# A two-layer graph network on one core: edge slots in halves of 64, and 15 instead of 13 blocks through the weighted dense matrix

## The chip, the cores and the metric

One core of a Trainium2 chip runs the whole program in one launch. The metric is the device time in microseconds (us), the median of several runs; lower is better. Engines are named as in the profile: PE is TensorE's matmul, PEld its weight load, DVE VectorE, ACT ScalarE, POOL GpSimd, SP the engine that only issues DMAs.

## The reference

6250 nodes with 128 features, 106250 edges sorted by destination (each of 50000 random pairs in both directions, and one self loop per node), one 128-wide attribute vector and one weight for each edge. What is computed:

```
h  = relu(layernorm(x))
m  = h[dst] @ W_i + h[src] @ W_j + edge_attr @ W_e          # one row per edge
x  = x + segment_sum(edge_weight * m, dst) + h @ W_self      # first layer
h  = relu(layernorm(x))
for l in (1, 2):                                             # two mean-aggregating layers
    h = mean over edges into the node of h[src] @ W_l.T + b_l + h @ W_r.T   (relu after the first)
x  = x + log_softmax(h)
```

Everything is fp32. Because the messages are linear, the first layer needs for each node the weighted sums of h[src], of edge_attr and of the weights; the later layers need the plain sum of h[src] and the number of edges.

## The kernel before, in words

Nodes are cut in 49 blocks of 128 (NB), edges in 831 tiles of 128 and these in 70 groups of 12 tiles (1536 edges).

**Gathered blocks of the first layer.** For blocks below BM (36) the source rows are fetched: for each group GpSimd issues 12 indirect DMAs, each 128 rows of h, into one of three buffers (`load_group`, line 879); SP loads the edge attributes beside them (line 852); `level1` (line 904) sums the edges of a tile with small one-hot matmuls, 24 matmul records a group, and `block_sum` (line 995) adds the groups that cover a block. The gather of group g+3 may start when `level1` of group g is through. That gives 52 groups (NGP).

**Dense blocks of the first layer.** For the 13 blocks from BM on only the edge attributes take that way (`load_q`, `level1_q`, line 948). The sum over h[src] is a dense product: a matrix Mt of 6272 by 128 per block (source node by destination node, entries the summed edge weights) is multiplied with h in 49 fp32 matmuls (`weigh`, line 1305).

**The count matmuls.** Mt, and for blocks below BG (38) the unweighted count matrix of the two later layers, are made by one-hot matmuls. A window is 4 destination nodes with 128 edge slots. An edge's source node s is written as 128 q + r. `hot` (DVE) makes for eight windows (an oct, a quarter block) Jt: for each slot the one-hot of (q, which of the 4 nodes), 196 columns in bf16 (line 1239), and Rt: for each slot the one-hot of r, 128 columns, for sixteen windows at once (line 1225). `count` multiplies Rt (stationary) by Jt (moving) for 4 windows at a time (a part): one matmul of 128x196 per window (line 1265). For the dense blocks the weights enter in three bf16 pieces: `hot` multiplies the R of the oct by each piece (RW and Rt, line 1236) and `count` runs three accumulating matmuls per window (lines 1261 to 1263). ACT copies each part's 784 columns out of PSUM, to bytes in Cb or to fp32 in Mt (line 1277); two PSUM buffers of two banks alternate. Cb goes to DRAM block by block. There are 38 x 4 unweighted and 13 x 4 weighted octs, 204 in all and 408 parts.

**Order of the work.** A planner at build time gives each task a place; each engine runs its tasks in that one order, with semaphores between engines. The parts are spread over the groups so that a running sum of weights (1 for an unweighted part, WM = 1.5 for a weighted one) keeps pace with the group number, from the group G0 = 1 to 6 before the last; `hot` runs LEAD = 1 oct ahead. Jt has NJ = 3 buffers, Rt has NR = 2.

**The later layers.** Bytes are cast to fp32r (lines 1394, 1396) and multiplied with the high and low part of h (line 1461) for 38 blocks; the other 11 are gathered again (lines 1500, 1535, 1580). The dense result, node on the moving side, is copied to aT (line 1477) and goes through W (line 1656).

Nodes to windows: `windows` computes the key of each slot from its source and its place in the window, `node_counts` the edges per node, `flip_tables` transposes both; all once, at the start.

Of the kernel before, what the change touches and what calls it, by code (L numbers as in the profile page):

```python
# [19 lines left out]
NB = 49  # L20
# [4 lines left out]
PADN = 6252  # L25
FAR = 30000
# [13 lines left out]
BM = 36  # L40
# [13 lines left out]
WM = 1.5  # L54
# [23 lines left out]
NJ = 3  # L78
NR = 2
# [17 lines left out]
def cover_blocks():  # L97
    out = []
    for g in range(NG):
        lo, hi = node_span(1536 * g, min(1536 * g + 1535, EP - 1))  # L100
        hi = min(hi, PADN + 1)
        out.append((lo // 128, min((hi + 127) // 128, NB)))
    out[-1] = (out[-1][0], NB)
    return out


def cand_start(w):
    return int(min(max((68 * w - 1030) // 128, 0), NT - NCAND))


CI, CIO, CI32, CP, CP32, CDUM, CTHR, CT0, CLB, CUB, CC1, CC2 = np.cumsum(
    [0, 128, 128, 32, 1, 1, 1, NWC, NWC, 1, 1, NWC]).tolist()
# [6 lines left out]
def constants():  # L119
# [14 lines left out]
    for k in range(NWC):  # L134
        w = 128 * k + p
        t0 = np.array([cand_start(v) for v in w])
        c[:, CTHR + k] = 4 * w
# [6 lines left out]
def layout(x, src, dst, ea, ew, wm, ws, w1l, b1, w1r, w2l, b2, w2r):  # L144
    pad = EP - E
    srcp = np.concatenate([src, np.zeros(pad, np.int32)])
    dstp = np.concatenate([dst, np.full(pad, PADN, np.int32)])
    ewp = np.concatenate([ew, np.zeros(pad, np.float32)])
    dstf = np.concatenate([dstp, np.full(256, FAR, np.int32)])
    srcf = np.concatenate([srcp, np.zeros(256, np.int32)])  # L150

# [6 lines left out]
    chk[:, KB:KB + 831] = dstf[(NT * p)[:, None] + 128 + np.arange(831)[None]]  # L158
# [6 lines left out]
    for k in range(NWC):  # L165
# [17 lines left out]
        "rec": np.ascontiguousarray(np.stack([srcf, dstf], 1).reshape(-1, 1)),  # L183
        "rcw": np.ascontiguousarray(np.stack([srcf, dstf, np.concatenate([ewp, np.zeros(256, np.float32)])
                                              .view(np.int32)], 1).reshape(-1, 1)),
        "eww": np.concatenate([ewp, np.zeros(256, np.float32)]).reshape(-1, 1),
# [5 lines left out]
def build(nc, A, out):  # L192
# [23 lines left out]
    with ctx:  # L216
# [19 lines left out]
        ip = ps[3][:, :].bitcast(BF16)[:, 0:196]  # L236
# [31 lines left out]
        Jt = sb("Jt", [128, NJ, 8, 196], BF16)  # L268
        Rt = sb("Rt", [128, NR, 16, 128], BF16)
        RW = sb("RW", [128, 2, 2, 8, 128], BF16)  # L270
# [50 lines left out]
        dix, wre, i196 = scope(("dix", [128, NIDX - NT], I32), ("wre", [128, NMW], F32), ("i196", [128, 196], BF16))  # L321
# [36 lines left out]
        rec2 = A["rec"].rearrange("(e two) o -> e (two o)", two=2)  # L358
# [18 lines left out]
        def common_dve(e):  # L377
# [14 lines left out]
            def checks():  # L392
# [6 lines left out]
                e.tensor_scalar(ck2[:, 0:831], chk[:, KA:KA + 831], 2, None, ALU.arith_shift_right)  # L399
                link(e, e.tensor_scalar(ck3[:, 0:831], chk[:, KB:KB + 831], 2, None, ALU.arith_shift_right))  # L400
# [342 lines left out]
        def slots(e):  # L743
# [6 lines left out]
            e.tensor_copy(i196[:, 0:128], iota)  # L750
            link(e, e.tensor_scalar(i196[:, 128:196], iota[:, 0:68], 128.0, None, ALU.add))
            e.tensor_copy(ps[3][:, 0:98], i196[:, :].bitcast(F32))
# [4 lines left out]
        def windows(e):  # L757
            e.wait_ge(s_wf, 16 * NWC)

            def field(c, out, f):  # L760
                f(out[:, 0:KW, :], winr[:, :, :, c], 0)
                link(e, f(out[:, KW:NWC, :], wewr[:, :, :, c], KW))

            field(1, wdl, lambda o, t, k: e.tensor_tensor(
                o, t, thr[:, k:k + o.shape[1]].unsqueeze(2).broadcast_to([128, o.shape[1], 128]), ALU.subtract))
            field(0, rows, lambda o, t, k: e.tensor_scalar(o, t, 7, 2, ALU.arith_shift_right, ALU.logical_shift_left))
            link(e, e.tensor_scalar(wky[:, :, :], wdl[:, :, :], 3.0, 512.0, ALU.is_gt, ALU.mult))
            link(e, e.tensor_tensor(rcm[:, :, :], wdl[:, :, :], wky[:, :, :], ALU.add))
            link(e, e.tensor_tensor(rcm[:, :, :], rcm[:, :, :], rows[:, :, :], ALU.add))
# [4 lines left out]
        def node_counts(e):  # L774
            here = rows[:, :, :].bitcast(F32)
            for j in range(4):
                link(e, e.tensor_scalar(here, wdl[:, :, :], float(j), None, ALU.is_equal))
                link(e, e.tensor_reduce(cnq[:, :, j], here, AX.X, ALU.add))
# [30 lines left out]
        def flip_weights():  # L809
            bank = hand(2, s_te, 9)  # L810

            def pe(e):
                bank(e)
                for k in range(NKW):
                    last = e.transpose(ps[2][:, 128 * k:128 * k + 128], wewr[:, k, :, 2].bitcast(F32), ident)
                last.then_inc(s_tt, 1)

            def dve(e):
                o = 32 * BM - 128 * KW
                T = [128, NMW, 2]  # L820
                e.wait_ge(s_tt, 9)
                link(e, e.tensor_copy(wp[:, 0, :, :], ps[2][:, o:o + NMW].unsqueeze(2).broadcast_to(T)))
                link(e, e.tensor_tensor(wre[:, :], ps[2][:, o:o + NMW], wp[:, 0, :, 0], ALU.subtract))
# [191 lines left out]
        def block_flip(b):  # L1015
# [16 lines left out]
            def act(e):  # L1032
                if n >= 2:
                    e.wait_ge(s_li0, n - 1)
                if b >= BM:
                    e.wait_ge(s_mm, 7 * (b - BM + 1))
                    e.activation(Tb[:, n % 2, 0:128], ps[2][:, 0:128], ACT.Copy)
# [177 lines left out]
        def hot(i):  # L1215
            k, mine = octs[i]

            def dve(e):
# [3 lines left out]
                if i % 2 == 0:  # L1222
                    if i >= 2 * NR:
                        e.wait_ge(s_cm, 2 * (i - 2 * NR + 2))
                    link(e, e.tensor_tensor(pairs(R), every(ip[:, 0:128], 16), each(remT[:, 8 * k:8 * k + 16, :], 64),  # L1225
                                            ALU.is_equal))
                if mine:
# [3 lines left out]
                    own = R[:, 8 * (i % 2):8 * (i % 2) + 8, :]  # L1231
# [3 lines left out]
                    for part, to in ((1, RW[:, m % 2, 0, :, :]), (2, RW[:, m % 2, 1, :, :]), (0, own)):  # L1235
                        e.tensor_tensor(pairs(to), pairs(own), each(wpp[:, part, 8 * (m % 4):8 * (m % 4) + 8, :], 64), ALU.mult)
                if i >= NJ:
                    e.wait_ge(s_cm, 2 * (i - NJ + 1))
                e.tensor_tensor(pairs(Jt[:, i % NJ, :, :]), every(ip, 8), each(keyT[:, 8 * k:8 * k + 8, :], 98),  # L1239
                                ALU.is_equal).then_inc(s_jr, 1)  # L1240
# [3 lines left out]
        def count(t):  # L1244
# [6 lines left out]
            def pe(e):  # L1251
# [790 lines left out]
```

## Time and profile before

| what | us |
|---|---|
| median of 3 runs | 2169.31 (2166.8 to 2171.59) |
| the profiled execution's own time | 2163.04 |
| its span, first to last instruction | 2160.4 |
| busy in the span: PE / PEld / DVE / ACT / POOL | 1397.0 / 1100.8 / 1046.1 / 793.1 / 1002.7 |
| mean granted clock of TensorE | 0.82 of 2.4 GHz |

The page cuts the span in 40 slices of 54 us. Its line for PE reads 0247576566566676576565555866777868778887: no slice of the first sixty per cent is full, and none of another engine is. The stretch from about 120 to 1320 us holds the gathered groups and the count matmuls, the stretch from 1440 us the two later layers.

### The profile page before, as it was taken

What the parts mean: (1) busy time and instruction counts of PE and PEld (TensorE: products, weight loads), DVE (VectorE), ACT (ScalarE), POOL (GpSimd) and SP (SyncE); (2) the same over time, 40 slices, a digit from 0 to 9 for tenths busy, and PEclk for the clock granted to TensorE, in tenths of its full rate; (3) what the DMA queues carried; (4) which work ended last, traced back from release to release, by engine and by line L of the source; (5) the groups of instructions that cost most, each with busy time, mean ns of one, the idle gap of its engine ahead of it and who ended that gap; (6) DMA issues with size and microseconds to landing.
All of it is one profiled execution on the core that took longest, in us unless ns stands there. A gap on an engine that the chain in (4) does not pass through costs nothing. (4 is left out here: it accounts for less than half of the span.)

```text
span 2160.4 us, 27393 instructions
## 1 busy us (share of the span) xinstructions
PE 1397.0 (65%) x9615; PEld 1100.8 (51%) x9615; DVE 1046.1 (48%) x2057; ACT 793.1 (37%) x1230; POOL 1002.7 (46%) x1044
## 2 busy tenths in 40 slices
PE   0247576566566676576565555866777868778887
PEld 0135465455445455465454333645566556566665
DVE  6744544545544554454544543533334435445555
ACT  4123332423323333333323443533334335344445
POOL 4753433443434443444434456244545541646652
PEclk9867787788878778788877767888889889879998
DMA  7334433423424333333224347444545454546553
GB/s 237 94 108 133 117 98 96 131 86 92 118 76 128 98 100 112 115 101 104 85 80 121 118 133 207 128 120 126 141 123 143 133 148 132 154 126 166 152 160 104
DMA packets 320638, 266.99 MB, mean 124 GB/s; under 512 B 32329, under 2 KB 298084, under 8 KB 320500
## 3 DMA queue, kind: packets, MB, share of 16 engines
q1 hardware_dynamic: 272836, 189.44, 29.8%
q0 software_dynamic: 33552, 69.34, 12.4%
q10 hardware_dynamic: 14112, 6.43, 1.0%
q8 instruction: 79, 1.29, 0.3%
q14 instruction: 59, 0.48, 0.1%
HBM read 212.08 MB, written 53.00 MB: 123 GB/s over the span
## 5 line engine op out<-in xcount | busy, mean ns | idle before, releaser
L879 POOL DMA_INDIRECT Dt<-h_d,idx x624 | 606.7, 972 | 728.3 <-PE ps L904 536.7
L1500 POOL DMA_INDIRECT Dg<-g_d,idx x390 | 371.1, 952 | 379.0 <-PE ps L1535 169.9
L1461 PE MATMUL pc<-Kt,hi 128*128 128x512 f32 (+1 forms) x980 | 419.4, 431 | 57.1 <-issue 24.5
L1461 PE MATMUL pc<-Kt,lo 128*128 128x512 f32 (+1 forms) x980 | 398.7, 410 | 1.5 <-issue 1.5
L1265 PE MATMUL pc<-Jt,Rt 128*128 128x196 bf16 x1216 | 176.1, 283 | 264.8 <-ACT Cb L1277 118.2
L1277 ACT ACTIVATE Cb<-pc 128x784 uint8<-128x784 f32 x304 | 242.4, 822 | 267.9 <-remote 163.3
L1396 ACT ACTIVATE Kt<-Ut 128x2048 fp32r<-128x2048 uint8 (+1 forms) x140 | 253.7, 1820 | 143.2 <-PE pc L1461 61.5
L1265 PEld LDWEIGHTS pc<-Jt,Rt 128*128 128x128 bf16 x1216 | 115.1, 109 | 318.5 <-issue 291.7
L1394 DVE CAST Kt<-Ut 128x1536 fp32r<-128x1536 uint8 (+1 forms) x140 | 229.0, 1641 | 78.5 <-PE pc L1461 52.2
L1461 PEld LDWEIGHTS pc<-Kt,hi 128*128 128x128 f32 x980 | 203.9, 208 | 107.4 <-issue 38.1
L1461 PEld LDWEIGHTS pc<-Kt,lo 128*128 128x128 f32 x980 | 202.9, 207 | 37.0 <-issue 1.2
L1305 PE MATMUL ps<-Mt,H 128*128 128x128 f32 x1274 | 194.5, 312 | 32.1 <-issue 31.4
L1239 DVE TENSOR_TENSOR Jt<-ps,keyT 128x1568 bf16<-128x1568 bf16 x204 | 196.3, 968 | 34.5 <-remote 26.9
L1305 PEld LDWEIGHTS ps<-Mt,H 128*128 128x128 f32 x1274 | 182.6, 225 | 38.0 <-issue 37.4
L1277 ACT ACTIVATE Mt<-pc 128x784 f32<-128x784 f32 x104 | 85.0, 823 | 257.6 <-PE pc L1263 182.6
L1183 DVE TENSOR_TENSOR rt<-ps,bia 128x128 f32<-128x128 f32 x98 | 28.5, 291 | 280.0 <-remote 146.0
L1225 DVE TENSOR_TENSOR Rt<-ps,remT 128x2048 bf16<-128x2048 bf16 x102 | 123.9, 1214 | 82.9 <-remote 61.7
L1261 PE MATMUL pc<-Jt,Rt 128*128 128x196 bf16 x416 | 112.0, 269 | 29.6 <-ACT Mt L1277 19.8
L904 PE MATMUL ps<-Dt,Sw 128*32 128x257 f32 x1248 | 98.1, 457 | 33.0 <-issue 13.3
L1262 PE MATMUL pc<-Jt,RW 128*128 128x196 bf16 x416 | 111.3, 268 | 3.3 <-issue 3.3
L1263 PE MATMUL pc<-Jt,RW 128*128 128x196 bf16 x416 | 111.1, 267 | 3.0 <-issue 3.0
L995 PE MATMUL ps<-Pt,OH 128*128 128x257 f32 x252 | 73.1, 436 | 46.3 <-issue 23.5
(162 smaller groups left out, 1637.1 us busy)
## 6 DMA issues: line engine op xcount, KB each, us to landing
Ut<-c_d SPq DMA_DIRECT2D x126, 448.0 KB
Dt<-in_ea SPq DMA_DIRECT2D x208, 192.0 KB
c_d<-Cb SPq DMA_DIRECT2D x38, 784.0 KB
Dq<-in_ea SPq DMA_DIRECT2D x77, 192.0 KB
Dt<-h_d,idx POOLq DMA_INDIRECT x624
g_d<-ht ACTq DMA_DIRECT2D x98, 64.0 KB
r_d<-rt SPq DMA_DIRECT2D x98, 64.0 KB
sp<-g_d SPq DMA_DIRECT2D x14, 448.0 KB
```

The lines of the kernel that those rows point to most:

```text
L879: e.indirect_dma_start(Dt[:, s, t, 0:128], None, h_d, bass.IndirectOffsetOnAxis(idx[:, c:c + 1], 0))\
L1225: link(e, e.tensor_tensor(pairs(R), every(ip[:, 0:128], 16), each(remT[:, 8 * k:8 * k + 16, :], 64), ALU.is_equal))
L1239: e.tensor_tensor(pairs(Jt[:, i % NJ, :, :]), every(ip, 8), each(keyT[:, 8 * k:8 * k + 8, :], 98), ALU.is_equal).then_inc(s_jr, 1)
L1261: e.matmul(dst, own, J, start=True, stop=False)
L1262: e.matmul(dst, RW[:, m % 2, 0, w, :], J, start=False, stop=False)
L1265: last = e.matmul(dst, own, J, start=True, stop=True)
L1277: e.activation(dst.rearrange("p q (w d) -> p w q d", d=4), src.rearrange("p w (q d) -> p w q d", d=4), ACT.Copy).then_inc(s_ce, 1)
L1305: last = e.matmul(ps[2][:, 0:128], H[:, q, :], Mt[:, q, :], start=(q == 0), stop=(q == NB - 1))
L1394: e.tensor_copy(dst, src).then_inc(s_kv, 1)
L1396: e.activation(dst, src, ACT.Copy).then_inc(s_ka, 1)
L1461: last = e.matmul(pc[:, k % AHEAD, 0:n], part[:, q, :], Kt[:, t % NK, j - q0, 0:n], start=(x == 0 and t % 2 == 0 and j == 0 and part is hi ...
L1500: e.indirect_dma_start(Dg[:, s, t, :], None, (g1_d, g2_d)[L], bass.IndirectOffsetOnAxis(idx[:, c:c + 1], 0)).then_inc(s_gg[s], 16)
```

## The change

A window keeps its 128 slots, but its slots 0 to 63 now hold edges of its first two nodes and slots 64 to 127 edges of the last two. So a half needs 98 columns (49 q times 2 nodes) where the window needed 196. `count` runs two matmuls per window and piece, each over 64 slots (64 rows of the array) and 98 columns, the first half into one PSUM bank and the second into the bank beside it; in each pair they stand one behind the other. The weight pieces are multiplied onto J (98 columns per window) instead of R (128). The ACT copy reads the two banks with another pattern and writes Cb and Mt with nodes in the order (half, window, node); where a product over Mt or Cb is taken out, the copy puts the nodes back in order (`in_order`): in `block_flip` within its copy, in `take` by one copy per 128 columns instead of one for the whole chunk. BM goes from 36 to 34, so 15 blocks are dense in the first layer; the first stage then has 49 instead of 52 gathered groups, and 23 instead of 20 groups of attributes alone. BG stays 38. WM 1.5 to 2.2, NJ 3 to 4, NR 2 to 3. The window starts, the checks on the input, the tables and the host's layout follow.

```
-BM = 36
+BM = 34
-WM = 1.5
+WM = 2.2
-NJ = 3
-NR = 2
+NJ = 4
+NR = 3
@@ hot, dve
+                J = Jt[:, i % NJ, :, :]
+                found = e.tensor_tensor(pairs(J), every(ip[:, 0:98], 8), each(keyT[:, 8 * k:8 * k + 8, :], 49),
+                                        ALU.is_equal)
                 if mine:
                     m = k - 4 * BM
+                    link(e, found)
                     if m >= 2:
                         e.wait_ge(s_cm, 2 * (octs.index((k - 2, True)) + 1))
...
-                    for part, to in ((1, RW[:, m % 2, 0, :, :]), (2, RW[:, m % 2, 1, :, :]), (0, own)):
-                        e.tensor_tensor(pairs(to), pairs(own), each(wpp[:, part, 8 * (m % 4):8 * (m % 4) + 8, :], 64), ALU.mult)
+                    for part, to in ((1, JW[:, m % 2, 0, :, :]), (2, JW[:, m % 2, 1, :, :]), (0, J)):
+                        found = e.tensor_tensor(pairs(to), pairs(J), each(wpp[:, part, 8 * (m % 4):8 * (m % 4) + 8, :], 49),
+                                                ALU.mult)
+                found.then_inc(s_jr, 1)
@@ count, pe
-                    dst = pc[:, 2 * (t % 2) + j // 2, 256 * (j % 2):256 * (j % 2) + 196]
-                    J = Jt[:, i % NJ, w, :]
-                    own = Rt[:, i // 2 % NR, w + 8 * (i % 2), :]
+                    products = [Jt[:, i % NJ, w, :]]
                     if mine:
...
+                        products += [JW[:, m % 2, a, w, :] for a in range(2)]
+                    for a, J in enumerate(products):
+                        for h in range(2):
+                            slot = slice(64 * h, 64 * h + 64)
+                            to = pc[:, 2 * (t % 2) + h, 128 * j:128 * j + 128].rearrange("p (d q) -> p d q", d=2)
+                            last = e.matmul(to[:, :, 0:NB], Rt[slot, i // 2 % NR, w + 8 * (i % 2), :],
+                                            J[slot, :].rearrange("p (d q) -> p d q", d=2),
+                                            start=(a == 0), stop=(a == len(products) - 1))
@@ count, act
+                o = 16 * (k % 4) + 8 * v
+                dst = (Mt if mine else Cb[:, n % 2, :, :]).rearrange("p q (h c) -> p h q c", h=2)[:, :, :, o:o + 8]
+                src = pc[:, 2 * (t % 2):2 * (t % 2) + 2, :].rearrange("p h (c q) -> p h q c", c=8)[:, :, 0:NB, :]
+                e.activation(dst, src, ACT.Copy).then_inc(s_ce, 1)
@@ take, dve
-                e.tensor_copy(aT[:, k % 2, 0:n], pc[:, k % AHEAD, 0:n]).then_inc(s_ge, 1)
+                for o in range(0, n, 128):
+                    last = e.tensor_copy(aT[:, k % 2, o:o + 128].rearrange("p (w h d) -> p w h d", h=2, d=2),
+                                         in_order(pc[:, k % AHEAD, o:o + 128]))
+                last.then_inc(s_ge, 1)
```

## Rows read from the trace of the kernel before

**Rows 1.** Busy time by stretch: length, engines with instruction counts, PEclk, DMA share, GB/s.

```profile
120.00:1320.00 1200.00, 747.71 (x6111) 603.08 (x6111) 595.62 (x1197) 413.48 (x710) 518.34 (x540) 0.78 0.37 107
1440.00:2161.00 721.00, 545.99 (x2977) 424.33 (x2977) 322.99 (x544) 299.29 (x401) 358.66 (x377) 0.87 0.50 137
```

**Rows 2.** The same for 42 gathers, each to 1 us past its last issue.

```profile
169.50:185.30 15.80, 8.04 (x79) 5.42 (x77) 8.47 (x14) 4.07 (x7) 11.48 (x12) 0.72 0.63 171
...
1276.10:1292.00 15.90, 7.37 (x52) 5.46 (x49) 8.06 (x15) 5.91 (x10) 11.52 (x12) 0.82 0.52 157
sum 666.50, PE 347.88 PEld 290.89 DVE 319.00 ACT 183.66 POOL 482.92; mean PE 8.28 PEld 6.93 DVE 7.60 ACT 4.37 POOL 11.50
```

**Rows 3.** The same for the 41 stretches between those gathers.

```profile
743.50:755.10 11.60, 8.57 (x68) 7.07 (x68) 8.80 (x20) 6.22 (x10) 0.00 (x0) 0.69 0.24 87
...
sum 456.00, PE 357.42 PEld 284.06 DVE 242.47 ACT 200.24 POOL 0.48; mean PE 8.72 PEld 6.93 DVE 5.91 ACT 4.88 POOL 0.01
```

**Rows 4.** The same for 13 gathers of the first later layer.

```profile
1725.50:1741.20 15.70, 12.09 (x49) 9.81 (x49) 4.57 (x6) 6.12 (x8) 11.30 (x12) 0.83 0.44 122
...
sum 204.10, PE 149.54 PEld 119.38 DVE 73.84 ACT 66.00 POOL 147.30; mean PE 11.50 PEld 9.18 DVE 5.68 ACT 5.08 POOL 11.33
```

**Rows 5.** Timeline 732 to 748: start, length, engine, line, tiles, [idle before].

```profile
731.85 1.73 PE L1305 MATMUL ps<-Mt,H 128*128 128x128 f32 x14
...
733.41 0.50 PE L1265 MATMUL pc<-Jt,Rt 128*128 128x196 bf16 x4
...
734.00 0.50 PE L1265 MATMUL pc<-Jt,Rt 128*128 128x196 bf16 x4
...
741.55 0.94 POOL L879 DMA_INDIRECT Dt<-h_d,idx  x1 [0.30 <-issue]
744.84 1.54 ACT L1277 ACTIVATE Cb<-pc 128x784 uint8<-128x784 f32 x2 [9.39 <-remote]
```

**Rows 6.** Timeline 600 to 612: the end of a gather, and a burst after it.

```profile
601.57 0.32 PE L1262 MATMUL pc<-Jt,RW 128*128 128x196 bf16 x1 [0.34 <-issue]
602.26 0.10 PEld L1263 LDWEIGHTS pc<-Jt,RW 128*128 128x128 bf16 x1 [1.25 <-issue]
602.96 0.32 PE L1263 MATMUL pc<-Jt,RW 128*128 128x196 bf16 x1 [1.08 <-issue]
...
607.87 0.25 PE L1261 MATMUL pc<-Jt,Rt 128*128 128x196 bf16 x1
...
607.95 0.25 PE L1262 MATMUL pc<-Jt,RW 128*128 128x196 bf16 x1
```

**Rows 7.** Timeline 2134 to 2161: tiled matmuls among full ones.

```profile
2136.20 0.40 PE L1461 MATMUL pc<-Kt,hi 128*128 128x512 f32 x1
...
2136.44 0.40 PE L1461 MATMUL pc<-Kt,lo 128*128 128x512 f32 x1
2136.77 0.59 PEld L1535 LDWEIGHTS ps<-Dg,Sg 128*32 128x32 f32 x24 [0.37 <-issue]
```

**Rows 8.** Groups of instructions by shape: busy us, mean ns, idle before by releaser.

```profile
L1277 ACT ACTIVATE Cb<-pc 128x784 uint8<-128x784 f32 x304 | 242.4, 822 | 267.9 <-remote 163.3 <-PE pc L1265 92.7 <-issue 9.9
L1396 ACT ACTIVATE Kt<-Ut 128x2048 fp32r<-128x2048 uint8 x126 | 239.1, 1906 | 139.0 <-PE pc L1461 58.4 <-remote 57.7 <-issue 16.3
...
L1239 DVE TENSOR_TENSOR Jt<-ps,keyT 128x1568 bf16<-128x1568 bf16 x204 | 196.3, 968 | 34.5 <-remote 26.9 <-PE pc L1265 5.0
L1305 PE MATMUL ps<-Mt,H 128*128 128x128 f32 x1274 | 194.5, 312 | 32.1 <-issue 31.4
...
L1225 DVE TENSOR_TENSOR Rt<-ps,remT 128x2048 bf16<-128x2048 bf16 x102 | 123.9, 1214 | 82.9 <-remote 61.7 <-PE pc L1265 11.8 <-issue 9.3
...
L1236 DVE TENSOR_TENSOR RW<-Rt,ps 128x1024 bf16<-128x1024 bf16 x104 | 66.5, 680 | 71.7 <-PE pc L1263 62.5 <-remote 8.6
...
L1042 ACT ACTIVATE Tb<-ps 128x384 f32<-128x384 f32 x36 | 17.7, 491 | 21.2 <-remote 18.4 <-PE ps L1029 2.0 <-issue 0.8
...
L1477 DVE COPY aT<-pc 128x512 f32<-128x512 f32 x18 | 12.3, 686 | 25.8 <-remote 11.4 <-PE pc L1461 8.1 <-issue 6.3
```

More of the change, by code:

```diff
@@ L146, in layout @@
     srcp = np.concatenate([src, np.zeros(pad, np.int32)])
[L147 removed]
+    dstp = np.concatenate([dst, np.full(pad // 2, PADN, np.int32), np.full(pad - pad // 2, PADN + 2, np.int32)])
     ewp = np.concatenate([ew, np.zeros(pad, np.float32)])
@@ L150, in layout @@
     srcf = np.concatenate([srcp, np.zeros(256, np.int32)])
+    ewf = np.concatenate([ewp, np.zeros(256, np.float32)])
+    srcl, dstl, ewl = [np.concatenate([np.full(LEADW, v, a.dtype), a]) for a, v in ((srcf, 0), (dstf, FAR), (ewf, 0))]
     def fold(a):
@@ L357, in build @@
         xb = blocks(A["x"])
-        rec2 = A["rec"].rearrange("(e two) o -> e (two o)", two=2)
+        rec2 = A["rec"][2 * LEADW:, :].rearrange("(e two) o -> e (two o)", two=2)
         def common_sp(e):
@@ L762, in field, with halves @@
                 link(e, f(out[:, KW:NWC, :], wewr[:, :, :, c], KW))
+            def halves(t):
+                return t.rearrange("p k (h s) -> p k h s", h=2)
+            node0 = con[:, CN0:CN0 + 2 * NWC].rearrange("p (k h) -> p k h", h=2)
             field(1, wdl, lambda o, t, k: e.tensor_tensor(
[L765 to L769, printed above, removed]
+                halves(o), halves(t),
+                node0[:, k:k + o.shape[1], :].unsqueeze(3).broadcast_to([128, o.shape[1], 2, 64]), ALU.subtract))
+            field(0, rows, lambda o, t, k: e.tensor_scalar(o, t, 7, None, ALU.arith_shift_right))
+            link(e, e.scalar_tensor_tensor(wky[:, :, :], wdl[:, :, :], -1.0, wdl[:, :, :], ALU.add, ALU.mult))
+            link(e, e.scalar_tensor_tensor(rcm[:, :, :], wky[:, :, :], 512.0, rows[:, :, :], ALU.mult, ALU.add))
+            link(e, e.scalar_tensor_tensor(rcm[:, :, :], wdl[:, :, :], float(NB), rcm[:, :, :], ALU.mult, ALU.add))
             field(0, rows, lambda o, t, k: e.tensor_scalar(o, t, 127, None, ALU.bitwise_and))
@@ L774, in node_counts @@
         def node_counts(e):
-            here = rows[:, :, :].bitcast(F32)
+            here = rows[:, :, 0:64].bitcast(F32)
             for j in range(4):
-                link(e, e.tensor_scalar(here, wdl[:, :, :], float(j), None, ALU.is_equal))
+                h = 64 * (j // 2)
+                link(e, e.tensor_scalar(here, wdl[:, :, h:h + 64], float(j % 2), None, ALU.is_equal))
                 link(e, e.tensor_reduce(cnq[:, :, j], here, AX.X, ALU.add))
@@ L1036, in act @@
                     e.wait_ge(s_mm, 7 * (b - BM + 1))
-                    e.activation(Tb[:, n % 2, 0:128], ps[2][:, 0:128], ACT.Copy)
+                    e.activation(Tb[:, n % 2, 0:128].rearrange("p (w h d) -> p w h d", h=2, d=2), in_order(ps[2][:, 0:128]),
+                                 ACT.Copy)
                     e.wait_ge(s_tr, n + 1)
@@ L1256, in pe @@
                     w = 4 * v + j
-                    dst = pc[:, 2 * (t % 2) + j // 2, 256 * (j % 2):256 * (j % 2) + 196]
-                    J = Jt[:, i % NJ, w, :]
-                    own = Rt[:, i // 2 % NR, w + 8 * (i % 2), :]
+                    products = [Jt[:, i % NJ, w, :]]
                     if mine:
-                        e.matmul(dst, own, J, start=True, stop=False)
-                        e.matmul(dst, RW[:, m % 2, 0, w, :], J, start=False, stop=False)
-                        last = e.matmul(dst, RW[:, m % 2, 1, w, :], J, start=False, stop=True)
-                    else:
-                        last = e.matmul(dst, own, J, start=True, stop=True)
+                        products += [JW[:, m % 2, a, w, :] for a in range(2)]
[6 more added lines that the diff above has]
+                                            start=(a == 0), stop=(a == len(products) - 1))
                 last.then_inc(s_cm, 1)
```

62 lines of the change are left out of this document (29 added, 33 removed).

## The prediction

> **What bounds the kernel now.** I read busy time by stretch first, then the timeline, then the groups by shape. From 120 to 1320 us PE is busy 62%, DVE 50%, ACT 34%, at a clock of 0.78 [rows 1]: no engine is full. The reason shows when the stretch is cut at GpSimd's gathers. In the 15.9 us of a gather PE is busy 8.3 us, in the 11.1 us to the next one 8.7 us, that is 52% against 79% [rows 2, 3]. One gather shows why. The count matmuls of 733.41 and 734.00 are through by 734.5, but the ACT copy that waits for the first starts at 744.84, after 9.39 us idle, and the last indirect DMA ended at 742.5 [rows 5]. At the end of another gather PE's own records, which wait for nothing, come 0.70 us apart (601.57, 602.26, 602.96), while after it they come 0.08 apart [rows 6]. So while a gather runs, signals and PE records pass slowly; about a microsecond after its last DMA everything goes on.
>
> Is it time that is lost, or is it a budget? A gather lets 66 matmuls pass in this stage and 58 in the later layers, where one streams 512 columns instead of 196 [rows 2, 4]: about the same number, though PE there is busy 73% instead of 52%. Counting the semaphore increments of PE, DVE and ACT that the trace has for the 42 gathers of [rows 2], the best fit is 0.127 us per matmul (with its weight load) and 0.295 us per increment, with 1.5 us left over; either alone leaves 3.1. With 63 matmuls starting inside and 28.5 increments that is 8.0 + 8.4 = 16.4 us. So about half of a gather's budget goes to the number of matmuls, whatever their size. That is what decides here, because the change makes more and smaller matmuls.
>
> A period is (1276.1 - 169.5) / 41 = 27.0 us. A stretch between gathers holds 77 matmuls, so 54% of the work lies there and the whole work of a period would take 11.1 / 0.54 = 20.6 us under the conditions between gathers. The planner spreads the parts over 45 periods (groups 1 to 46): 45 x 27.0 = 1215 us, work 45 x 20.6 = 925 us, of which 425 passes inside gathers, 9.45 each.
>
> **The change, part by part.**
>
> *Fewer gathers.* 49 groups instead of 52: 42 periods, 42 x 15.9 = 668 us under gathers instead of 716. The three groups' attributes go through the narrower path; their matmuls pass from 257 to 129 columns, which I cost at nothing (bounds -5 and +2 us).
>
> *Count matmuls.* Before: 304 parts x 4 + 104 x 12 = 2464, at 0.084 us in a burst [rows 6]: 207 us. After: 38 x 4 unweighted octs = 304 parts x 8, and 15 x 4 weighted = 120 parts x 24: 5312 half matmuls, 2656 pairs. No row shows a half over 64 rows. The nearest are the matmuls on 32 columns: 24 with their loads in 0.59 us, 0.025 each, four side by side [rows 7]. Lower bound per pair 98 columns, half of 0.084, so 0.042; upper bound for a pair whose halves do not overlap 0.084; if a narrow matmul costs what the wide one did, 0.168. I take two slots of 0.025, 0.050: 133 us, -74. The Trainium skill (TensorE: Matmul & The Clock Gate, Back-to-back issue gap) has a rule that speaks against this: a stream of loads and matmuls with 128 columns sustains about 81 ns each. The rows here have 84 ns at 196 columns and 25 ns for the tiled ones. By the skill's figure the 5312 would take an estimated 430 us.
>
> *Switches.* Going from a full matmul to a tiled one costs 2136.77 - 2136.44 = 0.33 us against 0.24 before it [rows 7], so 0.09. The count matmuls now become tiled. The two of [rows 5] are separate runs; the timeline has 230 such runs, about 240 after. Two switches each: +43 us, and 0 if 64-row tiles do not switch. The Trainium skill (TensorEngine Tiling (Array Packing), Key Properties) lists 64-row tiles as a mode of their own and says a change of mode drains the engine; by that the 43 us stand, without it they go.
>
> *Two more dense blocks.* 2 x 49 x 2 = 196 more matmul passes at 0.11 (14 in 1.73 us, the last one's tail of 0.3 included [rows 5]; the mean of 312 ns in [rows 8] is longer because they are pipelined): +22 us.
>
> PE together: -74 + 43 + 22 = -9 us at full clock; the clock between gathers averages 0.72 over the 41 stretches ([rows 3] has one at 0.69): -13 us.
>
> *DVE.* 1568 elements take 968 ns, 1024 take 680 [rows 8]: 0.53 ns per element and 138 ns, so 784 take 553. J: 204 x 0.968 to 212 x 0.553, -80 us. Pieces: 156 x 0.680 to 180 x 0.553, -7. R: 4 more at 1.214, +5. Sum -82 us. DVE is busy 53% between gathers beside PE's 79% [rows 3], so most of it is cover already; PE's idle fifth is what it can give back: -16 us. Bounds 0 and -82.
>
> *ACT.* 16 more copies at 0.822 [rows 8]: +13 us, hidden, ACT is at 44% between gathers [rows 3]. The copy reads PSUM with a new stride, shown by no row; ACT rows run from 0.93 (2048 elements in 1906) to 1.28 ns per element (384 in 491), so a copy is 0.73 to 1.00 us. I keep 0.82: 0 us. At 1.00 it is 76 us more on ACT, still under PE.
>
> *Buffers and waits.* NJ 4 and NR 3 loosen waits of 5.0 and 11.8 us [rows 8]. In a weighted oct J now waits for the pieces' buffers before it is signalled; behind it on DVE wait the next oct's tiles and the block sums. The same wait stood there for RW (62.5 us idle [rows 8]) and stays. I cost both at 0, bounds -15 and +15. WM moves parts from weighted to unweighted stretches: 0, same bounds.
>
> *Later layers.* `take` becomes 4 copies instead of one of 0.686 [rows 8]; a quarter of its elements with the 138 ns above is (686 - 138) / 4 + 138 = 275 ns, so +0.4 us for each of 20 chunks. DVE is 45% busy there [rows 1], and the products after it have a queue of other PE work, so I count +3 us (0 to +10).
>
> **The sum.** Work after: 925 - 13 - 16 = 896 us. Matmuls in the stage go from about 6100 to 6100 + 2848 + 196, x 1.5 [rows 1]; half the budget counts them, so a unit of work costs 1.25 times as much inside a gather. A gather then passes 9.45 / 1.25 x 896/925 = 7.3 us of work, 42 pass 308. Outside remain 588, 14.0 per period, 2.9 more than now. Those come late after the gather, when the clock is back: x 0.72/0.95 = 2.2, so 13.3 us. 42 x (15.9 + 13.3) = 1226 against 1215: +11, with `take` +14. Profiled time 2163.0 + 14 = 2177; the median of the runs shown lies 6.3 above that execution: 2184 us.
>
> **Rivals.**
>
> *Gathers cost time or signals, not matmuls.* The number of signals hardly changes. A gather passes 9.45 x 0.97 = 9.2; outside 511 us, 12.2 a period, 11.9 with the clock: 42 x 27.8 = 1168, -47, with `take` -44: 2125. For it: the increments per gather are also alike in both stages. Against it: the 0.70 us steps of PE records that carry no signal [rows 6].
>
> *DVE sets the pace between gathers.* All 82 us count, 66 more, two thirds of it outside: -44. 2140. For it: DVE feeds every part. Against it: PE's waits for DVE are small beside those for ACT [rows 8] and DVE is at 53%.
>
> *Halves do not overlap.* 0.084 a pair, +90 us at full clock, 0.66 of it outside at 0.95: +63. 2247. It decides from 0.055 us per pair on that the change is clearly slower. For it: no row shows the overlap. Against it: the 32-column tiles overlap.
>
> *Narrow matmuls gain nothing.* 0.168 a pair, 313 us more than my value, x 0.66 / 0.95 = +217: 2401. For it: no row has a full-width weight load closer than 0.08. Against it: the 25 ns of the tiled ones. The skill's figure above is a case of this one.
>
> If only matmuls counted in a gather, my sum would be +54, 2223; that is inside my case.
>
> **How the numbers follow.** My case has 0.50 (2150 to 2225 of its own), signals or time 0.13, DVE 0.15, halves one after the other 0.18, no gain 0.04. From no change a measurement here can tell about 0.2%, 4 us. My case is faster in a quarter of its half (0.12), the same in 0.07; the two fast rivals give 0.27, 0.01 of them within 0.2%. So faster 0.39, same 0.08, slower 0.53. The range that leaves out 2 in 10 is 2110 to 2260.
>
> **What would show it.** The steps are right if a gather of the count stage still passes 60 to 75 matmuls, periods are 28 to 30 us and stretches between gathers about 13; wrong if a gather passes 90 or more. Pairs of count matmuls should start 0.05 us apart in bursts, with 0.09 lost at each change to and from full ones; J at 0.55 us; the ACT copy at 0.82. A pair at 0.08 is the third rival; a stage under 1180 us at 0.05 is one of the first two.

## The result, and the profile after

The kernel after takes 2245.86 us (2235.57 to 2257.43, 10 runs) against 2165.6 us (2148.07 to 2175.81, 10 runs) for the kernel before beside it: a ratio of 1.0385, 95% interval 1.0348 to 1.0423. It is slower by some 80 us; I had forecast slower as the likelier side (0.53), but only 15 us over the median of the runs shown. The profiled execution took 2257.13 us (span 2255.3) against 2163.04 (2160.4).

First by stretch, with the columns of [rows 1]: the count stage, then the later layers.

```profile
120.00:1400.00 1280.00, 761.90 (x9091) 584.05 (x9092) 514.18 (x1225) 417.89 (x723) 489.11 (x508) 0.72 0.33 99
1440.00:2161.00 721.00, 550.96 (x2914) 428.02 (x2913) 314.50 (x550) 290.61 (x368) 341.93 (x360) 0.87 0.50 137
```

PE carries half as many instructions again in the stage, and is no fuller (60% of it, 62% before). The stage's mean granted clock is 0.72 instead of 0.78. The later layers look as before. The last count matmul shows where the time is. In the timeline (start, length, engine, line, tiles, idle before) it stands here in the kernel before:

```profile
1315.86 1.71 PE L1265 MATMUL pc<-Jt,Rt 128*128 128x196 bf16 x8 [7.29 <-ACT Cb L1277]
```

and here in the kernel after:

```profile
1394.04 0.52 PE L1278 MATMUL pc<-Jt,Rt 64*128 64x98 bf16 x8 [0.20 <-ACT Cb L1292]
```

So 77 of the 95 us between the two spans are in the count stage. The rest, 843 and 861 us, tells nothing: e9 below, which changes nothing there, has 857.

The 37 gathers of the stage, each to 1 us past its last issue, answer to [rows 2]:

```profile
606.30:622.20 15.90, 4.85 (x79) 2.74 (x71) 4.76 (x14) 2.61 (x6) 11.55 (x12) 0.63 0.38 104
...
sum 588.60, PE 247.62 PEld 184.75 DVE 207.07 ACT 110.56 POOL 427.00; mean PE 6.69 PEld 4.99 DVE 5.60 ACT 2.99 POOL 11.54
```

and the 36 stretches between them to [rows 3]:

```profile
744.00:757.00 13.00, 10.95 (x185) 8.68 (x187) 6.69 (x17) 6.53 (x12) 0.02 (x1) 0.75 0.04 11
...
sum 538.30, PE 442.14 PEld 351.85 DVE 252.84 ACT 247.85 POOL 0.59; mean PE 12.28 PEld 9.77 DVE 7.02 ACT 6.88 POOL 0.02
```

A gather is as long as before (15.9 us), but PE is busy 6.7 us in it instead of 8.3. The stretch to the next one has grown from 11.1 to 15.0 us, with 158 matmuls in it instead of 77. The mean PEclk of these rows is 0.72 between gathers, as before, and inside them 0.74 instead of 0.83.

The timeline shows the new matmuls, first in a burst, then at the end of a gather:

```profile
603.83 0.22 PE L1278 MATMUL pc<-Jt,Rt 64*128 64x98 bf16 x2
603.88 0.26 PE L1278 MATMUL pc<-JW,Rt 64*128 64x98 bf16 x4
...
603.97 0.21 PE L1278 MATMUL pc<-Jt,Rt 64*128 64x98 bf16 x2
...
604.11 0.21 PE L1278 MATMUL pc<-Jt,Rt 64*128 64x98 bf16 x2
...
616.38 0.82 ACT L1292 ACTIVATE Mt<-pc 128x784 f32<-128x784 f32 x1 [6.67 <-remote]
...
617.35 0.52 PE L1278 MATMUL pc<-Jt,Rt 64*128 64x98 bf16 x8 [7.58 <-ACT Mt L1292]
...
619.88 0.38 PE L958 MATMUL ps<-Dq,Sq 128*32 128x129 f32 x1 [0.81 <-issue]
620.60 0.62 PE L958 MATMUL ps<-Dq,Sq 128*32 128x129 f32 x2 [0.34 <-issue]
```

Six halves, three pairs, start every 0.14 us: 0.047 us a pair. In the gather ACT stands idle 6.67 us before its copy and PE then 7.58 us for that copy, and what waits for nothing (`issue`) comes 0.7 us apart, as in [rows 5, 6].

The groups by shape answer to [rows 8]:

```profile
L1292 ACT ACTIVATE Cb<-pc 128x784 uint8<-128x784 f32 x304 | 241.0, 824 | 256.6 <-remote 178.7 <-PE pc L1278 67.7 <-issue 9.5
L1319 PE MATMUL ps<-Mt,H 128*128 128x128 f32 x1470 | 220.1, 318 | 8.6 <-issue 8.6
L1278 PE MATMUL pc<-Jt,Rt 64*128 64x98 bf16 x3392 | 219.7, 236 | 328.0 <-ACT Cb L1292 171.6 <-issue 113.8 <-ACT Mt L1292 31.0
...
L1241 DVE TENSOR_TENSOR Jt<-ps,keyT 128x784 bf16<-128x784 bf16 x212 | 117.7, 560 | 48.0 <-remote 38.6 <-PE pc L1278 4.9 <-issue 1.0
L1278 PE MATMUL pc<-JW,Rt 64*128 64x98 bf16 x1920 | 109.4, 226 | 66.1 <-issue 66.0
...
L1252 DVE TENSOR_TENSOR JW<-Jt,ps 128x784 bf16<-128x784 bf16 x120 | 62.1, 558 | 187.0 <-PE pc L1278 139.7 <-remote 45.9
...
L1495 DVE COPY aT<-pc 128x128 f32<-128x128 f32 x76 | 16.8, 282 | 40.0 <-remote 23.4 <-PE pc L1478 15.2 <-issue 1.4
```

Every unit price in them is the forecast's: J 560 ns (553), the pieces 558 (553), the ACT copy 824 (822), `take` 282 (275). What they cost together was not. Of PE's idle time that another engine ends, the largest part is that for the ACT copy, 171.6 us here and 118.2 in the kernel before.

### The profile page after: what moved, and what is told of

It is laid out like the page before. It is cut to its first block and busy times, and to the rows that moved or that the text cites. A ratio compares the mean times of both kernels' runs of the same rounds, so it can differ in the third digit from the quotient of the medians.

```text
span 2255.3 us, 33649 instructions
## 1 busy us (share of the span) xinstructions
PE 1427.8 (63%) x12658; PEld 1093.2 (48%) x12658; DVE 966.9 (43%) x2150; ACT 800.2 (35%) x1248; POOL 967.9 (43%) x1008
## 5 line engine op out<-in xcount | busy, mean ns | idle before, releaser
L889 POOL DMA_INDIRECT Dt<-h_d,idx x588 | 572.1, 973 | 834.7 <-PE ps L914 654.1
L1278 PE MATMUL pc<-Jt,Rt 64*128 64x98 bf16 x3392 | 219.7, 236 | 328.0 <-ACT Cb L1292 171.6
L1278 PEld LDWEIGHTS pc<-Jt,Rt 64*128 64x128 bf16 x3392 | 137.7, 108 | 413.1 <-issue 362.7
L1319 PE MATMUL ps<-Mt,H 128*128 128x128 f32 x1470 | 220.1, 318 | 8.6 <-issue 8.6
L1319 PEld LDWEIGHTS ps<-Mt,H 128*128 128x128 f32 x1470 | 209.0, 229 | 15.6 <-issue 11.6
L1278 PE MATMUL pc<-JW,Rt 64*128 64x98 bf16 x1920 | 109.4, 226 | 66.1 <-issue 66.0
L1252 DVE TENSOR_TENSOR JW<-Jt,ps 128x784 bf16<-128x784 bf16 x120 | 62.1, 558 | 187.0 <-PE pc L1278 139.7
L1241 DVE TENSOR_TENSOR Jt<-ps,keyT 128x784 bf16<-128x784 bf16 x212 | 117.7, 560 | 48.0 <-remote 38.6
L1278 PEld LDWEIGHTS pc<-JW,Rt 64*128 64x128 bf16 x1920 | 81.2, 106 | 78.7 <-issue 78.7
L1077 DVE SCALAR_TENSOR_TENSOR tt<-ps,AB,xt 128x128 f32<-128x128 f32 x49 | 17.1, 348 | 234.0 <-PE ps L1071 131.6
```

The source lines that it names most:

```text
L889: e.indirect_dma_start(Dt[:, s, t, 0:128], None, h_d, bass.IndirectOffsetOnAxis(idx[:, c:c + 1], 0))\
L1241: found = e.tensor_tensor(pairs(J), every(ip[:, 0:98], 8), each(keyT[:, 8 * k:8 * k + 8, :], 49), ALU.is_equal)
L1252: found = e.tensor_tensor(pairs(to), pairs(J), each(wpp[:, part, 8 * (m % 4):8 * (m % 4) + 8, :], 49), ALU.mult)
L1278: last = e.matmul(to[:, :, 0:NB], Rt[slot, i // 2 % NR, w + 8 * (i % 2), :], J[slot, :].rearrange("p (d q) -> p d q", d=2), start=(a == 0) ...
L1319: last = e.matmul(ps[2][:, 0:128], H[:, q, :], Mt[:, q, :], start=(q == 0), stop=(q == NB - 1))
```

## The experiments

Ratios are to the kernel before, run beside it on the same chip. The kernel before took 2163 to 2166 us on some chips (the first comparison, e9 to e11, e14 to e17) and 2233 to 2242 us on others (e1 to e8, e12, e13, e18); these are called the faster and the slower chips here. The kernel after, profiled on one of each kind, has 14 of the 50 us of difference in the count stage and the rest in the later layers (spans 2255 and 2305 us; last count matmul 1394 and 1408). The kernel before has no trace from a slower chip. Differences in us are the ratio's, of 2166 us, unless said otherwise.

**What part of the change costs it.** e1 to e4 stand side by side on one chip. e1 cuts the matmuls of the kernel before:

```
-  e.matmul(dst, R, J, ...)
+  for c in (0, 98):
+      e.matmul(dst[:, c:c + 98], R, J[:, c:c + 98], ...)
```

> The kernel before, with every count matmul of 196 columns cut into two of 98 over all 128 rows: the same columns through the array, no row tiles, 2464 more pairs of weight load and matmul, the same signals. Theory A (in a gather TensorE is held per instruction and per signal, 0.13 to 0.15 us for a matmul with its load and 0.27 to 0.30 us for a semaphore increment, whatever the columns): 2210 to 2242 us, with the gathers' length unchanged near 16 us and more matmuls but less work done inside each. Theory B (the number of instructions does not matter, the loss of the change comes from the row tiles, the tile switches or the clock): only the cost of a second issue outside, about +6, so near 2172 us.

Measured: 1.0328 (1.0294 to 1.0361), +71 us of 2166. This is inside Theory A's range (1.020 to 1.035). Nothing of the change is in it but the number of matmuls, and it costs nearly all that the change costs.

e2 halves their number in the kernel after:

```
-  for j in range(4): ... Rt[slot, ..., w, :], J[slot, w, :]          # 98 columns
+  for j in (0, 2):   ... Rt[slot, ..., w, :], J[slot, w:w + 2, :]    # 196 columns
```

> The kernel after, with one matmul for a half of two neighbouring windows: 64 rows by 196 columns instead of two of 64 rows by 98, with the first window's weights for both (so the counts of every second window are left wrong: it is there for the time alone). Columns, row tiles, overlap of the halves and tile switches stay; the count matmuls fall from 5312 to 2656. Theory A: some 75 us off the stage from the gathers, 97 with the outside, so 2150 to 2170 us. Theory B (switches, clock, or work on another engine make the loss): within 10 us of the kernel after, 2235 to 2255 us.

Measured: 0.9835 (0.9797 to 0.9874). Against 1.0385, or 1.0257 for e5 on the same chip, 91 to 119 us are gone, more than Theory A gave. The last count matmul starts at 1313 us, against 1408 in e5. With half the matmuls, the same columns, tiles and switches, the kernel after would be faster than the kernel before.

e3 is the kernel after with `BM = 36`, e4 the kernel before with `BM = 34`.

> The kernel after with BM = 36: the halves alone, 13 blocks through the weighted dense matrix as before. Theory A: halves cost the surplus of instructions, weighted blocks cost theirs: 2205 us (about 40 of the 80 us lost are the halves'). Rival C (the whole loss is the halves'): 2245 us, as after. Rival D (the whole loss is the two more weighted blocks', whose matmuls are threefold): 2166 us, as before.

Measured: 1.0284 (1.0249 to 1.0318).

> The kernel before with BM = 34: 15 blocks through the weighted dense matrix alone, whole windows with one matmul each. It saves 3 of 45 gathers in the stage and adds the weighing and 2 matmuls more for each of two blocks' windows. Theory A: 2191 us (+25). Rival C: 2166 us or a little below, since the saved gathers pay for the blocks. Rival D: 2245 us. Rival E (the gathers cost their whole 9 us of lost pace each and the weighted blocks are hidden): 2130 to 2140 us.

Measured: 0.9961 (0.9939 to 0.9982). The 15 blocks alone are a small gain, 8 us; the halves alone are +61 us. e3 lies about midway between Theory A (1.018) and Rival C (1.037), e4 is Rival C's: my split of the loss (half to each) was wrong.

e5 is the kernel after again.

> The kernel after once more, beside the other runs on their chip: the same ratio to the kernel before as first measured, 1.0385, if a ratio carries from chip to chip. With it the halves alone (1.0284) and the 15 blocks alone (0.9961) can be set side by side.

Measured: 1.0257 (1.0178 to 1.0336), below the first interval. A ratio carries over from chip to chip only to about 1%. On this chip e5 and e3 (1.0284) do not differ beyond their intervals; set against the first ratio, the 15 blocks in halves would cost 1%.

e8 lets both halves run over all rows: `slot = slice(0, 128)`.

> The kernel after with each half matmul over all 128 rows: the same number of instructions, columns and signals, no row tiles, so no overlap of the halves and no tile switches (each half then counts both halves' slots: the separation is left out). Theory A: in the gathers nothing changes; outside 2656 pairs cost 84 to 100 ns instead of 45 and 219 times 0.19 us of switches go, in all 20 to 50 us above the kernel after, so a ratio of 1.045 to 1.065. Theory B (the row tiles and their switches are what costs): at or below the kernel after, 1.01 to 1.035.

Measured: 1.0338 (1.0252 to 1.0424), 18 us above e5 on the same chip by the ratios, with overlapping intervals. That is less than Theory A's 1.045 to 1.065, but not below the kernel after, as Theory B had it: row tiles and switches together are no loss that shows. In the traces the count stage ends at the same place (1408 us in e5 and in e8). A pair of half matmuls takes 0.090 us in the bursts of e8 instead of 0.045, so the halves do overlap; the switches, and a granted clock of 0.73 in the stage of e5 against 0.78 in that of e8, stand against this gain.

The same traces answer whether the lower clock of the kernel after makes the loss. In e8 the stage has the clock of the kernel before, 0.78, and ends some 90 us later than there; in e1 it has 0.76 and ends 102 us later (of each, some 14 may be the chip's). The loss comes without the fall of the clock.

e11 undoes the constants (`WM = 1.5`, `NJ = 3`, `NR = 2` in use).

> The kernel after with the constants of the kernel before (WM 1.5, three buffers of the match matrix and two of the rows in use instead of four and three). The forecast held these for nothing or nearly: within 0.5% of the kernel after, a ratio of 1.02 to 1.04. If they make the loss (a planner that puts the weighted blocks wrongly, gathers off their places): at or below the kernel with halves alone less its share, 1.01 or lower; if they save, above 1.045.

Measured: 1.0372 (1.0322 to 1.0423), against 1.0385 on another chip. They are worth nothing that shows.

**Is it the gathers?** e6 and e7 take the first layer's gathers out of both kernels:

```
-  for t in range(group_tiles(g)):
-      e.indirect_dma_start(Dt[:, s, t, 0:128], None, h_d, ...)        # GpSimd
+  edge_rows(e, Dt[:, :, :, 0:128], s, g, s_ga)                        # SP, plain
```

> The kernel before with the 12 indirect loads of GpSimd in each group of the first layer replaced by plain loads of edge rows from SP, of the same bytes (this leaves the gathering of the node rows out). Theory A (TensorE's instructions and signals are held while a gather runs, and only then): the stage is paced by the work outside everywhere, some 290 of 1215 us go, 0.87 of the kernel before. Rival: the transfers themselves, or another engine, hold the stage: 0.95 or more.

> The kernel after with the same replacement (gathering left out). Theory A: the work that a gather does not touch is smaller than in the kernel before (42 periods of 21.6 us against 45 of 20.6), so without gathers this kernel is 0.98 to 1.00 of the kernel before without gathers, and 0.85 to 0.87 of the kernel before as it is. Theory B (tile switches, a lower clock or a wait made by the new order carry the loss): it stays 60 to 80 us slower than the kernel before without gathers, a ratio of 1.03 or more between the two.

Measured: 0.7703 (0.7645 to 0.7761) and 0.7768 (0.7707 to 0.7828). Without the gathers some 500 us go (512 of 2236), not 290: my forecast counted only what passes slowly inside them. Between the two kernels the ratio is 1.008, with overlapping intervals, slightly above Theory A's 0.98 to 1.00 and far below Theory B's 1.03. This is the stage of e6 (columns of [rows 1]):

```profile
120.00:840.00 720.00, 601.01 (x5945) 504.11 (x5942) 573.80 (x1170) 395.58 (x691) 0.00 (x0) 0.97 0.57 173
```

and of e7:

```profile
120.00:840.00 720.00, 597.74 (x8802) 477.90 (x8802) 495.86 (x1196) 392.73 (x699) 0.00 (x0) 0.92 0.56 169
```

PE is busy 83% in both, at a clock of 0.97 and 0.92 instead of 0.78 and 0.72. How the 500 us divide into slow passage, idle time around the gathers and the lower clock is not shown. The last count matmul stands at 845 us in e18, which is e6 run again (below), and here, at 843, in e7:

```profile
842.58 0.52 PE L1268 MATMUL pc<-Jt,Rt 64*128 64x98 bf16 x8 [0.29 <-ACT Cb L1282]
```

The whole change, with its 2850 more matmuls, leaves the end of the stage where it was when no gather runs, and moves it by 77 us when they do. Theory B falls. (The change also takes work from DVE, so this alone does not say what the matmuls cost; e16 below does.)

e10 keeps GpSimd's 12 loads for a group and cuts their width to 32 columns.

> The kernel before with the same 12 indirect loads of GpSimd for each group, each of 32 instead of 128 columns of its 128 rows; the other 96 columns come by plain loads of edge rows from SP (the gathering of them is left out). Bytes and number of plain loads as in the kernel without gathers, GpSimd's instructions as in the kernel before. If what holds TensorE is GpSimd's making of the loads: 0.98 to 1.01. If it is the gathered bytes on their way: three quarters of the 0.23 that fell without gathers, so 0.80 to 0.85.

Measured: 1.0146 (1.0084 to 1.0207). The gathered bytes are not what holds the engines: with three quarters of them gone a gather still takes 15.9 us, with 62 matmuls in it (63 in the kernel before, counted the same way). The 1.5% more may be the plain loads added on SP; that is not shown. What remains is GpSimd's issue of 12 indirect loads of 128 rows, or the number of rows in flight, which this run leaves as it was.

**What of an instruction is held?** e9 gives three of four count matmuls of the kernel before a signal of their own:

```
+  if j < 3:
+      last.then_inc(s_xx, 1)
```

> The kernel before with three more semaphore increments of TensorE in each part of four count matmuls (some 1176 in all, on a semaphore that nothing waits for): no more instructions, no more columns. Theory A (in a gather a signal of TensorE costs 0.27 to 0.30 us beside the 0.13 to 0.15 of a matmul): 46% of the count matmuls fall into gathers, 1176 x 0.46 x 0.28 = 151 us of a gather's time, which held work at 1.74 us for 1 outside, so +87 us, a ratio of 1.04; 1.03 to 1.05 allowed. Rival F (only the number of matmuls counts, the term for signals is an artefact of the fit): 1.00.

Measured: 1.0023 (0.9992 to 1.0054). The trace has 26 PE increments in a gather instead of 10, and its gathers are as those of [rows 2]:

```profile
168.90:184.80 15.90, 7.89 (x79) 5.25 (x78) 9.24 (x15) 4.13 (x7) 11.53 (x12) 0.71 0.65 171
...
sum 666.10, PE 346.47 PEld 289.12 DVE 321.19 ACT 186.27 POOL 482.94; mean PE 8.25 PEld 6.88 DVE 7.65 ACT 4.44 POOL 11.50
```

Theory A as I had it falls here: a signal that rides on a matmul costs nothing that shows. The price of 0.295 us was a fit, not a cause, at least for PE's signals; those of ACT and DVE, which the fit counted too, were not varied by themselves.

e12 puts an increment by itself ahead of each count matmul, e13 a second load of the same weights:

```
+  e.sem_inc(s_xx, 1)      # e12
+  e.ldweights(own)        # e13
```

> The kernel before with one more instruction in TensorE's queue ahead of each count matmul, an increment by itself on a semaphore that nothing waits for (some 2400 in all): it needs the sequencer and not the array. Rival I (a gather holds every instruction of TensorE's queue alike, so a pair of load and matmul counts for two): the matmuls that start inside a gather fall from 62 to about 50, and the time is 1.02 or more. Rival M (what is held is the work of the array, loads and matmuls): still 60 to 64 matmuls in a gather, and 1.00 to 1.01.

Measured: 1.0227 (1.0197 to 1.0256). One of its gathers, and their sum:

```profile
213.70:229.70 16.00, 6.75 (x51) 5.29 (x48) 4.56 (x10) 2.81 (x7) 11.64 (x12) 0.74 0.39 103
...
sum 621.10, PE 302.02 PEld 242.66 DVE 248.96 ACT 141.48 POOL 450.76; mean PE 7.74 PEld 6.22 DVE 6.38 ACT 3.63 POOL 11.56
```

> The kernel before with one more weight load, of the same weights, ahead of each count matmul (some 2400 loads, no more matmuls, columns or signals). If a load is held in a gather like a matmul (rivals I and L), matmuls inside a gather fall from 62 to about 50 and half of the 0.033 of the cut kernel comes, 1.015 to 1.025 (more if the loads are not hidden outside). If only matmuls are held (rival M2): still 60 to 64 in a gather and 1.00 to 1.01.

Measured: 1.0245 (1.0208 to 1.0281). The same of e13:

```profile
212.80:228.50 15.70, 6.96 (x53) 6.08 (x95) 4.42 (x9) 2.56 (x6) 11.33 (x12) 0.73 0.37 105
...
sum 617.70, PE 283.33 PEld 245.38 DVE 247.09 ACT 139.14 POOL 447.50; mean PE 7.26 PEld 6.29 DVE 6.34 ACT 3.57 POOL 11.47
```

Both drive matmuls out of the gather, 51 and 53 here. The mean counts of the gather rows, with the instructions that only wait or signal counted in the trace (the view leaves them out):

| kernel | matmuls | loads | wait or signal alone | all of PE's queue |
|---|---|---|---|---|
| before | 66 | 64 | 8 | 138 |
| e9, more signals | 66 | 63 | 8 | 137 |
| e12, increments alone | 57 | 55 | 29 | 141 |
| e13, more loads | 56 | 79 | 6 | 141 |
| e1, cut | 74 | 71 | 6 | 151 |
| after | 75 | 71 | 6 | 152 |

So a gather of this stage lets through about 140 instructions of PE's queue, some 0.11 us each, whatever they are: load, matmul or wait. That is rival I. The two kernels of narrow matmuls get a tenth more through, not twice as many. It is no fixed number: in the gathers of the first later layer [rows 4], with their wide matmuls, 58 matmuls, 57 loads and 7 waits pass, 122 in all.

**Only in gathers?** e16 and e17 are e1 and e12 without the gathers, e18 is e6 once more.

> The kernel before without the first layer's gathers (gathering left out) and with every count matmul cut in two: 2464 more pairs of load and matmul where no gather runs. If the 0.0328 of the cut kernel came from the gathers, this is 0.770 to 0.775 of the kernel before, as without the cut. If the pairs cost the same everywhere, 0.80.

> The same without gathers, with one added increment by itself ahead of each count matmul instead. If the 0.0227 of e12_queue came from the gathers, 0.770 to 0.775. If such an instruction costs the same everywhere, 0.79 or more.

> The kernel before without gathers once more, as the base of the two runs before it (first measured at 0.7703 where the kernel before took 2236 us; those two ran where it took 2165). If added instructions cost only in gathers, this is 0.785 to 0.79; if they cost the same everywhere, 0.77 or lower.

Measured: 0.7852 (0.7826 to 0.7878), 0.7942 (0.7913 to 0.7970) and 0.7708 (0.7658 to 0.7758). The ratios don't settle it, since e16 and e17 ran on a faster chip (2165 us) and e18 on a slower one (2233). The end of the stage says more. It is here in e18:

```profile
845.15 0.50 PE L1255 MATMUL pc<-Jt,Rt 128*128 128x196 bf16 x4 [0.76 <-ACT Cb L1267]
```

here in e16:

```profile
852.76 0.52 PE L1255 MATMUL pc<-Jt,Rt 128*128 128x98 bf16 x8 [0.69 <-ACT Cb L1268]
```

here in e17:

```profile
867.11 0.74 PE L1256 MATMUL pc<-Jt,Rt 128*128 128x196 bf16 x4 [0.44 <-ACT Cb L1270]
```

and, with gathers, here in e1:

```profile
1418.04 1.71 PE L1265 MATMUL pc<-Jt,Rt 128*128 128x98 bf16 x16 [0.29 <-ACT Cb L1278]
```

and here in e12:

```profile
1386.16 0.81 PE L1266 MATMUL pc<-Jt,Rt 128*128 128x196 bf16 x4 [0.29 <-ACT Cb L1280]
```

The cut costs 8 us of the stage without gathers and 102 with them (1418 against 1316); the increments cost 22 and 70. e1 and e12 come from slower chips and are set against a trace from a faster one, so some 14 of the 102 and 70 may not be theirs. For e16 and e17 it is the other way round, so the 8 and 22 may be too small; if the chip counts as much there, they are 22 and 36. Even so the pairs of load and matmul cost at least four times as much with gathers as without. Of the price of the increments a third is paid everywhere, perhaps more than half.

**The other way round.** e14 is e4 without waits that PE has waited for already, e15 the same for ScalarE and VectorE too:

```
+  def wait_ge(self, s, v):
+      if v > self.seen.get(id(s), 0):
+          self.seen[id(s)] = v
+          self.e.wait_ge(s, v)
```

> The kernel before with 15 blocks through the weighted matrix (0.9961) and without those waits of TensorE that it has already waited for, to the same count or a higher one: 501 of 1101 instructions that only wait go, nothing else changes. The run with 2464 added increments cost 0.0227; by number, 501 fewer give 0.0046, so 0.990 to 0.993. If an instruction that waits was not held in a gather like the others, 0.996 stays.

> The same, and the repeated waits of ScalarE (828 to 518) and VectorE (808 to 529) go too. If a gather holds the queues of these engines each for itself in the same way and they are on the path in it, another 0.002 to 0.004 below e14_waits_pe; if only TensorE's queue decides in a gather, the same as e14_waits_pe within 0.002.

Measured: 0.9932 (0.9902 to 0.9962) and 0.9890 (0.9857 to 0.9924). e14 is at the edge of what 20 ns for each removed instruction gives; against e4, on another chip, it is 0.003 better, with overlapping intervals. The intervals of e14 and e15 overlap too, so the share of the other two engines is likely but not shown. e15's gathers:

```profile
250.10:266.00 15.90, 9.39 (x74) 7.76 (x72) 12.79 (x21) 7.01 (x11) 11.54 (x12) 0.82 0.53 159
...
sum 635.20, PE 339.44 PEld 281.04 DVE 319.63 ACT 179.67 POOL 460.75; mean PE 8.49 PEld 7.03 DVE 7.99 ACT 4.49 POOL 11.52
```

71 matmuls and 68 loads pass, with 4 waits instead of 8. e15 beats both kernels: it is 24 us below the one before, and by the two ratios 3.6 to 4.8% below the one after. How much of the 24 us is the waits' is less sure: e4, with the 15 blocks alone, has 8 of them on another chip.

## Why the prediction was right in its side and wrong in its size

That the side came out right says little: slower had 0.53. The result, 2246, lies inside the range 2110 to 2260, beside the value of a rival (2247) that the trace refutes. Of the prediction's own signs a gather with 60 to 75 matmuls held (70 start in one), periods of 28 to 30 us and stretches of 13 did not (30.9 and 15.0).

*A gather has a budget, and the number of matmuls is charged to it.* Right, and it decides the case: e1, e2, e7.

*Half of the budget goes to signals (0.295 us each), half to matmuls (0.127).* Wrong; this is the step that failed. e9 took PE's signals from 10 to 26 a gather at no cost, and e12 and e13 showed that the charge is per instruction in PE's queue. For the change that means that nearly the whole budget counts the matmuls. The text had that case priced, 2223 us, and set it aside in favour of the fit. The fit had the smaller residual, but it rested on how gathers happen to differ within one kernel, and no row had told signals from what comes with them.

*Work outside 14.0 us a period, 13.3 with the clock back.* Wrong, the second step: the stretch is 15.0 us at 0.72, the same clock as before, and its later part does not average 0.95. Over all periods, counted from a gather's first issue, the granted clock averages 0.57, 0.69, 0.82 and 0.87 in the four steps of 2 us from 20 to 28 us; before it was 0.65, 0.81, 0.90 and 0.96. No run isolates this step. The credit was 0.7 us x 42 = 29 us. With only the number of matmuls counted and no credit, the same sum gives a gather that passes 6.1 us, stretches of 15.2 us and a time of some 2265 us, against 15.0 and 2246 measured.

*Work 896 us, 7.3 passing in a gather.* The first held: in the 37 gathers 70 matmuls start on average, in the stretches 157; a period's work is 15.0 x (157 + 70) / 157 = 21.6 us under outside conditions, some 907 for 42. In a gather 6.6 passes instead of 7.3. 42 periods of (1286.1 - 175.1) / 36 = 30.9 us are 1296 us, against the forecast's 1226 and 1215 before. So of the 70 us that the forecast missed in the stage, some 29 are the work that does not pass in gathers (0.7 a period), 29 the clock's credit and 11 the work.

*Pairs at 0.050 us.* Right, 0.047 in the timeline above, 0.045 in unweighted bursts. The Trainium skill's rule (TensorE: Matmul & The Clock Gate, Back-to-back issue gap) of about 81 ns for each load and matmul, which it gives for 128 columns, does not hold for 98 columns here: it would be 162 ns a pair. Nor does it for full-width matmuls, which start every 44 ns in the bursts of e1.

*Switches 0.09 us each way.* Right: in the trace the step from a full matmul to a tiled one is 207 ns against 111, back 136 against 45, over 219 runs instead of 240. The Trainium skill (TensorEngine Tiling (Array Packing), Key Properties) says that a change of mode drains the engine, and the trace agrees in so far. Neither this nor the overlap decided: with the clock they nearly cancel (e8), as the forecast's -74 and +43 do not quite.

*DVE 82 us less, 16 of them gained.* DVE's busy time fell by 79 us (1046.1 to 966.9). e3 and e1 have the same number of matmuls, and differ by 0.4% (10 us) in favour of e3, in which overlap, switches, clock and DVE are all contained. No run has DVE's share by itself, so the 16 are neither shown nor refuted.

*Two blocks more: 3 gathers fewer, 22 us of weighing.* The weighing matmuls became 220 us busy from 195 [rows 8], near the 22 taken. With whole windows the fewer gathers more than pay for it (e4, -8 us).

*The rivals.* "Cost time or signals", 2125: refuted by e1 and e9. "DVE sets the pace", 2140: refuted by the stretches between gathers, where DVE is busy 7.0 of 15.0 us beside PE's 12.3 and the stage still became longer; in e6 and e7, without gathers, DVE falls from 574 to 496 us busy and the stage's end stays. "Halves do not overlap", 2247: the right number for the wrong reason, since a pair takes 0.047 us. A time near a rival's says nothing without the row that the rival names. "Narrow gains nothing", 2401: refuted by the same row, and for full width by the 44 ns of e1.

Open: what in a gather holds the queues. e10 excludes the bytes. Whether it is GpSimd's own work or the number of row transfers was not separated. Open too is why the halves on 64 rows run at a lower granted clock (e5 against e8).

## What to carry to other kernels

While GpSimd issues indirect DMAs, count PE's instructions, not its columns or busy time: here a matmul of half the size took the same place there, and so did an increment or a wait by itself. Before matmuls are cut smaller, look at what share of them falls into such stretches. Repeated waits can be taken out of the queues too; here that brought at most 0.7% (e15 against e4), which is within what ratios differ from chip to chip. A fitted price that decides the sum should be taken as a range whose ends are each term alone.

## What the runs showed that I had not expected

- Without the first layer's gathers the kernel takes 0.770 of its time, though GpSimd is busy only 606 of 2160 us with them; the stage goes from 1316 to 845 us and its clock from 0.78 to 0.97.
- In a 15.9 us gather of the count stage PE's queue passes 137 to 152 instructions in six kernels that differ up to twofold in their count matmuls.
- A semaphore increment that rides on a matmul costs nothing that shows (1176 of them, 1.0023 +- 0.003), one by itself does (2464 of them, +49 us, 20 ns each on average).
- The same half matmuls on 64-row tiles had a granted clock of 0.73 in the stage, over all 128 rows 0.78 (e5, e8), and the stage took as long.
- Quartering the width of the indirect loads left a gather at 15.9 us.
- The kernel before differed by some 3% from chip to chip; in the kernel after 36 of 50 us of such a difference lay in the later layers.
